# First recurrence tile without its seed: a bias operand in tanh, zeros from VectorE, and another order of the work

## The chip, the cores and the metric

The kernel runs on one core of one Trainium2 chip. The metric is the device time of one execution, in microseconds; lower is better. The kernel before has 146.02 us as the median of 3 runs (144.54 to 146.12).

## The reference

x holds 8 sequences of 128 steps with 128 features (1024 tokens). Two blocks follow each other. The first runs a recurrence over the steps and a mixture of 16 experts on its states:

```python
xW = x @ Wx + b                       # recurrence, over 128 steps, 8 sequences abreast
h_t = tanh(h_{t-1} @ Wh + xW_t)       # h_0 = cond
s = sigmoid(h @ Wg.T)                 # gate: 2 of 4 groups, 4 experts of these
w = top4(s) / sum(top4(s)) * 2.5
y = sum_e w_e * ((silu(h @ W1[e].T + b1[e]) * (h @ W3[e].T + b3[e])) @ W2[e].T + b2[e])
x = x + y
```

The second scales x by the condition, multiplies it by a 128x128 matrix with demodulation, and applies two linear layers with ternary weights and 8-bit rounding of each token (128 to 512 to 128, an exact gelu between them); x is added at the end. Outputs are compared at 1024 tokens by 128.

## The kernel before, in words

Tokens stand in the order of steps: tile i (128 tokens) is 16 steps of the recurrence, for 8 sequences. Step n of the recurrence (RNN n) is one float32 product of TensorE, 128 by 8 columns, into the step's place in a PSUM bank, and TANH n on ScalarE, which reads this place and writes the state into `hs`. A float32 product is two records in the trace, two passes. What the place holds before is the bias and the input product: VectorE copies the bias column into the bank (`first_seeded` for tile 0, `SEED` 0 and 1 for the others), and XIN i adds `Wx` times the inputs of tile i. Tile 0 lies in bank `m_ps`, tiles 1 to 7 in `rnn_ps`. XIN 1 to 7 must stand before step 16.

The start: GpSimd writes zeros into `warm_sb`. TensorE multiplies them into three banks, which marks these banks as written, so that later products with start=False accumulate; `marked` counts these. START_KEEPS further zero products follow, and then TensorE waits for `xw_in` (the first inputs and Wx) and `first_seeded`. In the first 12 steps two zero products of 512 columns (WARM) stand behind each step.

Everything else is in an order that `build_orders` works out when the program is built. It holds a table of operations with lengths, and for each engine picks the next one by rank plus `LIFT`; the constants `PE_SLIP`, `ACT_SLIP`, `KEEP_SLIP`, `MARGIN`, `RNN_START` say how far work may reach past the time at which a step of the recurrence is due. Where its plan has TensorE idle it writes a zero product of 256 columns (KEEP, KEEP_A) into the order. Each engine then runs its own list strictly as written, with waits on semaphores; a KEEP is executed whether or not there is a gap.

Names in the order: A and B are the first and third expert matrices of one expert (job j, 80 jobs over 5 chunks of tiles; for chunks of two tiles each is three passes of split operands, 256 columns, which need one record each), SILU on ScalarE and HIDDEN on VectorE finish a job, W weights it by the gate, Y sums the experts into `y_ps`, FIN opens and FIN_READ reads such a sum (sum 3 is that of tiles 4 and 5, sum 5 that of tile 7). Z, X, XO, AMAX1, SCALE1, RECIP1, ROUND1, Q, Q_READ, HP, HP_READ, GELU, AMAX2, ROUND2, T2, T2_READ, OUT, OUT_READ take each tile i through the second block. Here the stretch from RNN 0 to RNN 127 is called the recurrence, that from RNN 127 to the last Y (Y 95) the middle, and what follows the end.

```python
if kind == "RNN":
    ...
    pe.matmul(rnn_bank(n * BATCH, BATCH), wh_sb, prev, start=False, stop=True, ...)
```

Of the kernel before, what the change touches and what calls it, by code (L numbers as in the profile page):

```python
# [7 lines left out]
ACT = mybir.ActivationFunctionType  # L8
# [5 lines left out]
P = 128  # L14
BATCH = 8
# [3 lines left out]
STEPS_PER_TILE = P // BATCH  # L19
# [7 lines left out]
HIDDEN = 512  # L27
# [14 lines left out]
READ2_ON_DVE = (0, 4,)  # L42
# [5 lines left out]
START_KEEPS = 2  # L48
# [59 lines left out]
def weighted_on_dve(u):  # L108
# [13 lines left out]
RNN_START = 4.4  # L122
PE_SLIP, ACT_SLIP, KEEP_SLIP, MARGIN = 0.06, 0.05, 0, 0.05

LIFT = {
    "HIDDEN": 364, "W": -289, "Y": -133, "FIN": -106, "FIN_READ": -192, "XF": -44, "XT": 20, "XB":
    41, "GATE": 182, "SCORES": 270, "SCORES_READ": -36, "TANH_S": 252, "EXP": 369, "SIG1": 155,
# [9 lines left out]
TURNS = [(("W", 1), ("HIDDEN", 29)), (("HP", 2), ("Y", 59))]  # L137
# [158 lines left out]
def build_orders():  # L296
# [192 lines left out]
def adaln_ffn(nc, xw, hw, WgT, W1T, W3T, W2T, b1T, b3T, b2e,  # L489
              condT, Wc, F1T, F2T, fb1, fb2, we_dram, out):  # L490
    with ExitStack() as ctx:
# [6 lines left out]
        def sem(name):  # L498
            return ctx.enter_context(nc.semaphore(name))
# [3 lines left out]
        wx_sb, xT_sb = xw_sb[:, 0:P], xw_sb[:, P:P + TOKENS]  # L503
# [57 lines left out]
        first_seeded = sem("first_seeded")  # L561
# [164 lines left out]
        def _(pool):  # L726
# [8 lines left out]
            pool.memset(warm_sb[:], 0.0).then_inc(warm_ready, 1)  # L735
# [122 lines left out]
        def _(dve):  # L858
# [466 lines left out]
```

## Time and profile before

| | |
|---|---|
| median of 3 runs | 146.02 us (144.54, 146.02, 146.12) |
| the profiled execution | 144.6 us |
| its span in the trace | 142.8 us |
| TensorE busy, weight loads busy | 138.5 us, 127.5 us |
| VectorE, ScalarE, GpSimd busy | 109.8, 81.6, 18.1 us |
| last step of the recurrence | 91.6 us |

The span begins with the first instruction of the core and ends with the last; the execution's time has 1.8 us around it. The profiled execution lies near the lowest of the three runs, 1.4 us under their median. TensorE is busy in 97% of the span, but this counts products of zeros too, so it doesn't say how much of the work is needed.

### The profile page before, as it was taken

What the parts mean: (1) busy time and instruction counts of PE and PEld (TensorE: products, weight loads), DVE (VectorE), ACT (ScalarE), POOL (GpSimd) and SP (SyncE); (2) the same over time, 40 slices, a digit from 0 to 9 for tenths busy, and PEclk for the clock granted to TensorE, in tenths of its full rate; (3) what the DMA queues carried; (4) which work ended last, traced back from release to release, by engine and by line L of the source; (5) the groups of instructions that cost most, each with busy time, mean ns of one, the idle gap of its engine ahead of it and who ended that gap; (6) DMA issues with size and microseconds to landing.
All of it is one profiled execution on the core that took longest, in us unless ns stands there. A gap on an engine that the chain in (4) does not pass through costs nothing.

```text
span 142.8 us, 3536 instructions
## 1 busy us (share of the span) xinstructions
PE 138.5 (97%) x1110; PEld 127.5 (89%) x1110; DVE 109.8 (77%) x429; ACT 81.6 (57%) x276; POOL 18.1 (13%) x62
## 2 busy tenths in 40 slices
PE   6999999999999999999999999999999999999993
PEld 1557999999999899999999999889999887999982
DVE  4300599989996996389995489999785999888883
ACT  3122556457892466564265556697576204797861
POOL 3000300073000240000040000142010000210200
PEclk9999999999999999999999999999999999999999
DMA  2793960700008000692000590000059300000111
GB/s 56 287 418 79 215 264 19 268 21 0 0 25 270 7 0 5 133 378 84 2 5 5 181 394 17 0 5 0 0 114 344 141 0 2 5 18 0 41 37 55
DMA packets 6402, 13.90 MB, mean 97 GB/s; under 512 B 1424, under 2 KB 2928, under 8 KB 6000
## 3 DMA queue, kind: packets, MB, share of 16 engines
q1 hardware_dynamic: 6240, 13.61, 28.8%
q8 instruction: 9, 0.15, 0.4%
q10 hardware_dynamic: 144, 0.07, 0.2%
q14 instruction: 9, 0.07, 0.2%
HBM read 13.08 MB, written 0.59 MB: 96 GB/s over the span
## 4 chain that ended last, share of the span: by engine, by line
PE 83%; DVE 6%; DMA 5%; issue 3%; ACT 1%; SPq 0%; DVEq 0%
PE a L1128 19%; PE b L1128 18%; PE y_ps L1236 12%; PE rnn L1168 9%; PE y_ps L1140 4%; PE y_ps L1144 4%; DMA we_bc<-we_dram 3%; PE b L1236 3%; DVE hid L1034 2%; PE m_ps L1168 2%; DMA hw_sb<-hw 2%; PE a L1263 2%; PE rnn L1242 1%; DVE hid L1025 1%; PE rnn L1116 1%
## 5 line engine op out<-in xcount | busy, mean ns | idle before, releaser
L1025 DVE SCALAR_TENSOR_TENSOR hid<-b,b_sb,gate_u 128x256 f32<-128x256 f32 (+1 forms) x80 | 33.6, 427 | 9.0 <-PE b L1128 7.5
L786 ACT ACTIVATE hs<-rnn 128x8 f32<-128x8 f32 x112 | 19.8, 177 | 28.9 <-PE rnn L1168 28.1
L810 ACT ACTIVATE gate_u<-a,b_sb 128x256 f32<-128x256 f32 (+1 forms) x80 | 32.8, 428 | 4.8 <-PE a L1128 2.5
L1168 PEld LDWEIGHTS rnn<-hs,hw_sb 128*128 128x128 f32 x224 | 34.1, 190 | 1.2 <-ACT hs L786 0.2
L1168 PE MATMUL rnn<-hs,hw_sb 128*128 128x8 f32 x224 | 32.9, 219 | 0.0
L1236 PE MATMUL y_ps<-hid,w_sb 128*128 128x128 f32 (+1 forms) x160 | 31.7, 325 | 0.0
L1034 DVE TENSOR_TENSOR hid<-hid,we_bc 128x128 f32<-128x128 f32 (+1 forms) x96 | 26.9, 328 | 1.5 <-DMA we_bc<-we_dram 1.5
L1236 PEld LDWEIGHTS y_ps<-hid,w_sb 128*128 128x128 f32 x160 | 24.4, 191 | 1.3
L1128 PE MATMUL b<-hs_hi,w_lo 128*128 128x256 f32 x48 | 15.3, 319 | 0.0
L1128 PE MATMUL a<-hs_hi,w_lo 128*128 128x256 f32 x48 | 15.2, 316 | 0.0
L1128 PE MATMUL a<-hs_hi,w_hi 128*128 128x256 f32 x48 | 14.7, 307 | 0.0
L1128 PE MATMUL a<-hs_lo,w_hi 128*128 128x256 f32 x48 | 14.1, 295 | 0.0
L1128 PE MATMUL b<-hs_hi,w_hi 128*128 128x256 f32 x48 | 14.1, 294 | 0.0
L1128 PE MATMUL b<-hs_lo,w_hi 128*128 128x256 f32 x48 | 14.0, 291 | 0.0
L1128 PE MATMUL b<-hs,w_sb 128*128 128x128 f32 x64 | 13.8, 300 | 0.0
L1128 PE MATMUL a<-hs,w_sb 128*128 128x128 f32 x64 | 13.3, 292 | 0.0
L775 POOL TENSOR_SCALAR deq<-step,f_scale 128x1 f32<-128x1 f32 x16 | 4.9, 312 | 53.1 <-DVE step L1083 53.1
L987 DVE COPY scores<-m_ps 128x16 f32<-128x16 f32 x8 | 1.3, 167 | 11.5 <-PE m_ps L1186 11.5
L1128 PEld LDWEIGHTS a<-hs,w_sb 128*128 128x128 f32 x64 | 9.7, 192 | 0.0
L1128 PEld LDWEIGHTS b<-hs,w_sb 128*128 128x128 f32 x64 | 9.7, 192 | 0.0
L1128 PEld LDWEIGHTS a<-hs_hi,w_lo 128*128 128x128 f32 x48 | 9.1, 189 | 0.5 <-issue 0.2
L1128 PEld LDWEIGHTS b<-hs_hi,w_lo 128*128 128x128 f32 x48 | 9.1, 190 | 0.3 <-DVE hid L1025 0.2
(157 smaller groups left out, 253.4 us busy)
## 6 DMA issues: line engine op xcount, KB each, us to landing
we_bc<-we_dram SPq DMA_DIRECT2D x12, 512.0 KB, 5.5
we_bc<-we_dram SPq DMA_DIRECT2D x8, 256.0 KB, 3.8
w_sb<-W1T SPq DMA_DIRECT2D x1, 1024.0 KB, 5.3
w_sb<-W3T SPq DMA_DIRECT2D x1, 1024.0 KB, 7.3
w_sb<-W2T SPq DMA_DIRECT2D x1, 1024.0 KB, 8.7
out<-out_sb SPq DMA_DIRECT2D x8, 64.0 KB, 1.5
xw_sb<-xw SPq DMA_DIRECT2D x1, 448.0 KB, 3.1
f_sb<-F1T SPq DMA_DIRECT2D x1, 256.0 KB, 2.8
```

The source lines that it names most:

```text
L775: pool.tensor_scalar(deq[:, one], step[:, one], f_scale[:, which:which + 1], None, ALU.mult).then_inc(deq_ready[which], 1)
L786: act.activation(hs[:, cols], rnn_bank(n * BATCH, BATCH), ACT.Tanh).then_inc(h_ready, 1)
L810: act.activation(gate_u[:, n % U_RING, 0:w], a_ps[n % 2][:, 0:w], ACT.Silu, bias=b1_sb[:, e:e + 1]).then_inc(silu_ready, 1)
L1025: dve.scalar_tensor_tensor(out=hid[:, n % H_RING, 0:w], in0=b_ps[n % 2][:, 0:w], scalar=b3_sb[:, e:e + 1], in1=gate_u[:, n % U_RING, 0:w], ...
L1034: dve.tensor_tensor(values, values, weights, ALU.mult).then_inc(weighted_dve, 1)
L1116: pe.matmul(rnn_bank(i * P, P), wx_sb, xT_sb[:, tile_cols(i)], start=False, stop=False, skip_group_check=True)
L1128: ins = pe.matmul(ps[:, 0:w], left[:, ex], right[:, cols], start=(p == 0), stop=last)
L1140: pe.matmul(y_ps[:, 256:512], warm_sb[:, 0:P], warm_sb[:, 0:256], start=first, stop=False, skip_group_check=True)
L1144: pe.matmul(y_ps[:], warm_sb[:, 0:P], warm_sb[:], start=True, stop=False, skip_group_check=True)
L1168: pe.matmul(rnn_bank(n * BATCH, BATCH), wh_sb, prev, start=False, stop=True, skip_group_check=True).then_inc(z_ready, 1)
L1236: pe.matmul(sum_bank(m)[:, 0:SUMS[m][1] * P], w2_sb[:, expert_cols(e)], weighting(n)[0], start=False, stop=(e == EXPERTS - 1), skip_group_ ...
L1263: last = pe.transpose(banks[b][:, k * P:(k + 1) * P], hp[:, n, k * P:(k + 1) * P], ident[:])
```

## The change

The first tile gets no seed copy any more. XIN 0 starts its bank (start=True), so no zero product into `m_ps` is needed, and the first 16 tanh have the bias as their operand. The zeros are written by VectorE as its first instruction, no longer by GpSimd. Ahead of the first inputs stand two marking products, three wide zero products and one of 256 columns. The planner's constants, its `LIFT` table and `TURNS` are others, and so is the order of nearly everything; T2_READ 4 goes from VectorE to ScalarE.

```diff
-READ2_ON_DVE = (0, 4,)
+READ2_ON_DVE = (0,)
-START_KEEPS = 2
+START_KEEPS = 3
-RNN_START = 4.4
-PE_SLIP, ACT_SLIP, KEEP_SLIP, MARGIN = 0.06, 0.05, 0, 0.05
+RNN_START = 4.0
+PE_SLIP, ACT_SLIP, KEEP_SLIP, MARGIN = 0.25, 0, 0.16, 0.15
 LIFT = {
-    "HIDDEN": 364, "W": -289, "Y": -133, "FIN": -106, "FIN_READ": -192, "XF": -44, "XT": 20, "XB":
+    "HIDDEN": 321, "W": -280, "Y": -130, "FIN": -104, "FIN_READ": -145, "XF": -11, "XT": 16, "XB":
...
-TURNS = [(("W", 1), ("HIDDEN", 29)), (("HP", 2), ("Y", 59))]
+TURNS = [(("RECIP2", 2), ("Z", 4)), (("OUT_READ", 1), ("SCALE1", 4)), (("SCALE1", 3), ("W", 69)), (("W", 60), ("SCORES_READ", 7))]
...
-            pool.memset(warm_sb[:], 0.0).then_inc(warm_ready, 1)
...
-                    act.activation(hs[:, cols], rnn_bank(n * BATCH, BATCH), ACT.Tanh).then_inc(h_ready, 1)
+                    bias = {"bias": bias_col} if n < STEPS_PER_TILE else {}
+                    act.activation(hs[:, cols], rnn_bank(n * BATCH, BATCH), ACT.Tanh, **bias).then_inc(h_ready, 1)
...
+            dve.memset(warm_sb[:], 0.0).then_inc(warm_ready, 1)
             for t in (gmax, g_take):
...
-            dve.wait_ge(marked, 3)
+            dve.wait_ge(marked, 2)
             dve.wait_ge(rnn_in, 16)
-            dve.tensor_copy(rnn_bank(0, P), bias_col.broadcast_to([P, P])).then_inc(first_seeded, 1)
...
-                pe.matmul(rnn_bank(i * P, P), wx_sb, xT_sb[:, tile_cols(i)], start=False, stop=False,
+                pe.matmul(rnn_bank(i * P, P), wx_sb, xT_sb[:, tile_cols(i)], start=i == 0, stop=False,
...
-            for bank in (m_ps, *rnn_ps):
+            for bank in rnn_ps:
                 pe.matmul(bank[:], warm_sb[:, 0:P], warm_sb[:], start=True, stop=False, skip_group_check=True).then_inc(marked, 1)
             for _ in range(START_KEEPS):
                 keep_wide()
+            keep_warm(False, 0)
             pe.wait_ge(xw_in, 16)
-            pe.wait_ge(first_seeded, 1)
             rnn_inputs(0)
```

What the order makes of this on TensorE, at the steps 11 to 16 of the recurrence in the kernel before (L1168 is the step, L1144 the WARM product, L1116 is XIN, L1140 a KEEP, L1186 the gate's scores):

```order
L1168 MATMUL m_ps<-hs,hw_sb 128x8
L1144 MATMUL y_ps<-warm_sb 128x512 x2
L1168 MATMUL m_ps<-hs,hw_sb 128x8
L1116 MATMUL rnn0<-xw_sb 128x128 x2
L1168 MATMUL m_ps<-hs,hw_sb 128x8
L1116 MATMUL rnn0<-xw_sb 128x128
L1116 MATMUL rnn1<-xw_sb 128x128
L1168 MATMUL m_ps<-hs,hw_sb 128x8
L1116 MATMUL rnn1<-xw_sb 128x128 x2
L1168 MATMUL m_ps<-hs,hw_sb 128x8
L1116 MATMUL rnn1<-xw_sb 128x128
L1140 MATMUL y_ps<-warm_sb 128x256
```

The changed kernel at its steps 5 to 7 on TensorE, the same names one line higher:

```order
L1167 MATMUL m_ps<-hs,hw_sb 128x8
L1143 MATMUL y_ps<-warm_sb 128x512 x2
L1115 MATMUL rnn0<-xw_sb 128x128
L1167 MATMUL m_ps<-hs,hw_sb 128x8
L1143 MATMUL y_ps<-warm_sb 128x512
L1115 MATMUL rnn0<-xw_sb 128x128
L1143 MATMUL y_ps<-warm_sb 128x512
```

The same two rows of WARM with an XIN between them follow at steps 7 to 11. And the changed kernel from step 11 to step 13:

```order
L1167 MATMUL m_ps<-hs,hw_sb 128x8
L1143 MATMUL y_ps<-warm_sb 128x512
L1115 MATMUL rnn1<-xw_sb 128x128
L1143 MATMUL y_ps<-warm_sb 128x512
L1167 MATMUL m_ps<-hs,hw_sb 128x8
L1139 MATMUL y_ps<-warm_sb 128x256 x4
L1167 MATMUL m_ps<-hs,hw_sb 128x8
L1139 MATMUL y_ps<-warm_sb 128x256 x4
```

So the seven XIN have gone from steps 12 to 15, where they stood in place of WARM, to steps 5 to 11, where they stand beside it; four KEEP stand in each of steps 12 to 15.

The other place is behind the last Y. TensorE before, from the last two Y (L1236, bank b0) to X 7 (L1242); L1263 is T2, L1257 HP:

```order
L1236 MATMUL b0<-hid,w2_sb 128x128 x2
L1140 MATMUL y_ps<-warm_sb 128x256
L1263 MATMUL m_ps<-ident,hp 128x128 x4
L1263 MATMUL a0<-ident,hp 128x128 x4
L1257 MATMUL b1<-f1_q,qT 128x512
L1140 MATMUL y_ps<-warm_sb 128x256
L1242 MATMUL rnn1<-wc_sb,zT 128x128
```

TensorE in the changed kernel, the same place (L1280 is OUT):

```order
L1235 MATMUL b0<-hid,w2_sb 128x128 x2
L1262 MATMUL a0<-ident,hp 128x128 x4
L1139 MATMUL y_ps<-warm_sb 128x256 x4
L1256 MATMUL b1<-f1_q,qT 128x512
L1280 MATMUL m_ps<-f2_q,q2T 128x128 x4
L1262 MATMUL a1<-ident,hp 128x128 x4
L1241 MATMUL rnn1<-wc_sb,zT 128x128
```

One T2 has moved ahead of the last Y, three more KEEP, an OUT and another T2 have come before X 7.

## Rows read from the trace of the kernel before

**Rows 1.** Four stretches: length, busy us of PE, PEld, DVE, ACT, POOL; granted clock.

```profile
4.39:14.93 10.54, 10.54 (x73) 6.68 (x72) 0.48 (x1) 2.83 (x16) 0.00 (x0) 1.00 0.79 285
14.93:91.62 76.69, 76.52 (x659) 75.10 (x658) 64.84 (x261) 45.97 (x195) 10.99 (x31) 1.00 0.32 104
91.62:129.45 37.83, 37.56 (x266) 34.76 (x266) 32.60 (x130) 23.32 (x49) 4.69 (x17) 1.00 0.19 59
129.45:142.80 13.35, 11.00 (x112) 9.79 (x109) 9.54 (x31) 8.23 (x16) 1.10 (x4) 1.00 0.12 36
```

**Rows 2.** Timeline of the start: start us, us, engine, line, what.

```profile
0.79 0.07 DVE L869 MEMSET gmax<- 128x20 f32 x1 [0.79 <-PEq L1317]
...
1.30 0.61 PE L1148 MATMUL m_ps<-warm_sb 128*128 128x512 bf16 x1 [1.30 <-POOL warm_sb L735]
...
1.42 0.91 DVE L874 MEMSET weT<- 128x1024 f32 x1 [0.16 <-issue]
...
2.55 1.06 PE L1144 MATMUL y_ps<-warm_sb 128*128 128x512 bf16 x2
...
3.37 0.34 SPq L689 DMA_DIRECT2D xw_sb<-xw  x1
3.39 0.29 DVE L960 COPY m_ps<-hw_sb 128x128 f32<-128x128 f32 x1 [1.06 <-DMA hw_sb<-hw]
...
3.83 0.77 PE L1116 MATMUL m_ps<-xw_sb 128*128 128x128 f32 x2 [0.22 <-DVE m_ps L960]
```

**Rows 3.** Timeline of TensorE, steps 11 to 17 of the recurrence.

```profile
11.85 0.59 PE L1144 MATMUL y_ps<-warm_sb 128*128 128x512 bf16 x2
12.28 0.37 PE L1168 MATMUL m_ps<-hs,hw_sb 128*128 128x8 f32 x2
12.51 0.69 PE L1116 MATMUL rnn<-xw_sb 128*128 128x128 f32 x4
13.03 0.29 PE L1168 MATMUL m_ps<-hs,hw_sb 128*128 128x8 f32 x2
...
13.70 0.29 PE L1168 MATMUL m_ps<-hs,hw_sb 128*128 128x8 f32 x2
...
14.82 0.27 PE L1140 MATMUL y_ps<-warm_sb 128*128 128x256 bf16 x1
14.93 0.39 PE L1168 MATMUL rnn<-hs,hw_sb 128*128 128x8 f32 x2
```

**Rows 4.** Timeline: one tanh, and the next step's weight load.

```profile
8.76 0.18 ACT L786 ACTIVATE hs<-m_ps 128x8 f32<-128x8 f32 x1 [0.48 <-PE m_ps L1168]
...
8.98 0.30 PEld L1168 LDWEIGHTS m_ps<-hs,hw_sb 128*128 128x128 f32 x2 [0.31 <-ACT hs L786]
```

**Rows 5.** Groups of ScalarE by shape: busy us, mean ns of one.

```profile
L786 ACT ACTIVATE hs<-m_ps 128x8 f32<-128x8 f32 x16 | 2.8, 177 | 9.6 <-PE m_ps L1168 9.6
...
L836 ACT ACTIVATE qT<-m_ps,minus_magic 128x128 bf16<-128x128 f32 x6 | 2.2, 363 | 1.0 <-PE m_ps L1250 1.0
L832 ACT ACTIVATE x1b<-m_ps 128x128 f32<-128x128 f32 x8 | 2.2, 270 | 1.6 <-PE m_ps L1246 1.6
```

**Rows 6.** Timeline of TensorE where it waits, before FIN 1 and FIN 4.

```profile
46.54 0.39 PE L1168 MATMUL rnn<-hs,hw_sb 128*128 128x8 f32 x2
...
47.10 0.46 PE L1231 MATMUL y_ps<-weT,b2e_sb 128*128 128x128 f32 x2 [0.17 <-DVE x1T L1043]
...
119.76 0.46 PE L1231 MATMUL y_ps<-weT,b2e_sb 128*128 128x128 f32 x2 [0.27 <-DVE x1T L1043]
```

**Rows 7.** Timeline of the end.

```profile
130.76 0.39 PE L1242 MATMUL rnn<-wc_sb,zT 128*128 128x128 f32 x2
...
131.47 0.74 DVE L1096 SCALAR_TENSOR_TENSOR hp<-b,deq,fb_bc 128x512 f32<-128x512 f32 x1
...
133.49 0.48 ACT L823 ACTIVATE q_f<-o_sb,magic,inv_step 128x128 f32<-128x128 f32 x1
...
135.02 0.69 DVE L1077 TENSOR_SCALAR q2T<-a 128x512 bf16<-128x512 f32 x1 [0.25 <-PE a L1263]
```

More of the change, by code:

```diff
@@ L121 @@
 SEEN = 0.06
-RNN_START = 4.4
-PE_SLIP, ACT_SLIP, KEEP_SLIP, MARGIN = 0.06, 0.05, 0, 0.05
+RNN_START = 4.0
+PE_SLIP, ACT_SLIP, KEEP_SLIP, MARGIN = 0.25, 0, 0.16, 0.15
 LIFT = {
-    "HIDDEN": 364, "W": -289, "Y": -133, "FIN": -106, "FIN_READ": -192, "XF": -44, "XT": 20, "XB":
-    41, "GATE": 182, "SCORES": 270, "SCORES_READ": -36, "TANH_S": 252, "EXP": 369, "SIG1": 155,
[6 rows of a table removed]
-TURNS = [(("W", 1), ("HIDDEN", 29)), (("HP", 2), ("Y", 59))]
+    "HIDDEN": 321, "W": -280, "Y": -130, "FIN": -104, "FIN_READ": -145, "XF": -11, "XT": 16, "XB":
+    -3, "GATE": 186, "SCORES": 270, "SCORES_READ": -40, "TANH_S": 343, "EXP": 357, "SIG1": 176,
[6 rows of a table added]
+TURNS = [(("RECIP2", 2), ("Z", 4)), (("OUT_READ", 1), ("SCALE1", 4)), (("SCALE1", 3), ("W", 69)), (("W", 60), ("SCORES_READ", 7))]
 GATE_SHARED = (5, 9, 12)
@@ L300, in build_orders @@
     same = lambda kind, n: [(kind, n - 1)] if n else []
-    for kind, t in (("SEEDS", 3.6), ("X_IN", 7.5), ("MOE_IN", 12.0), ("L1_IN", 17.5), ("DOWN_IN", 20.5), ("START", RNN_START)):
+    for kind, t in (("SEEDS", 3.4), ("X_IN", 7.5), ("MOE_IN", 12.0), ("L1_IN", 17.5), ("DOWN_IN", 20.5), ("START", RNN_START)):
         put("DMA", kind, 0, 0.0, t)
@@ L560, in adaln_ffn @@
         warm_ready, marked, seeded = sem("warm_ready"), sem("marked"), [sem("seeded0"), sem("seeded1")]
-        first_seeded = sem("first_seeded")
         z_ready, h_ready = sem("z_ready"), sem("h_ready")
```

12 rows, old and new, of the table LIFT are left out of this document.

## The prediction

> **What bounds the kernel now.** I read the busy times of four stretches first [rows 1]. TensorE's matmul records fill all of steps 0 to 15 (10.54 of 10.54 us), 76.52 of 76.69 us of the rest of the recurrence and 37.56 of 37.83 us of the middle. In the end there is slack. That could be filler (products of zeros) that costs nothing, so I read how a step is paced. A step of the recurrence occupies TensorE for 0.23 us, two WARM take 0.43 us, and the next step starts right behind them: 0.66 us in all. A step with two XIN behind it is 0.67 us long (13.03 to 13.70), so an XIN, two passes, costs (0.67 - 0.23) / 2 = 0.22 us, and a KEEP costs 0.11 us [rows 3]. Nothing overtakes: TensorE runs its matmuls as written, and one more product behind a step delays the next step by its whole length as soon as the step is full.
>
> The other limit of a step is the round trip. A tanh starts at 8.76, takes 0.18, and the weight load of the next step, which had waited 0.31 us for it, starts at 8.98 [rows 4]. With the tanh 0.41 us behind the start of its product, the round trip is 0.655 us. Two WARM are of just that length. So a step lasts as long as the longer of its contents on TensorE and 0.655 us. Summed over steps 16 to 126 with these prices the old order gives 75.9 us, and the trace has 76.69 [rows 1]; the 0.8 us over are stalls, the largest before FIN 1: step 63 starts at 46.54, its product and the waiting FIN should be 0.24 us apart and are 0.56 us apart [rows 6].
>
> **The start.** TensorE starts on zeros at 1.30, when GpSimd has written them. VectorE's first instruction starts at 0.79; a memset takes it 0.07 us for 20 columns and 0.91 us for 1024, so 256 words take about 0.27 us: zeros at 1.06, TensorE at 1.11. The wide zero products stand (2.55 - 1.30) / 3 = 0.42 us apart in this stretch [rows 2]. Five wide ones and one of half the width end 5.5 x 0.42 = 2.31 us later, at 3.42. The first inputs are there by then, since SyncE, which waits for both transfers, goes on at 3.37. Before, XIN 0 stood behind the seed copy, which waited for its transfer (3.39 and 0.29 us), and started at 3.83 [rows 2]. I take 3.83 - 3.42: **-0.4 us**, bounds -0.5 and -0.2 (the inputs land later, or TensorE is still at the slow pace for longer, relative to the first step). The 0.42 us of a 512-column product against 0.215 us later is 1.2 against 2.4 GHz, though the row's granted clock says 1.00. The seed copies of the other tiles are far from being due. GpSimd loses a memset; it has nothing urgent.
>
> **Bias operand in 16 tanh.** The trace has no tanh with one. The nearest rows are two reads of the same 128x128 of `m_ps` by ScalarE: without a bias tensor 270 ns, with one 363 ns, 93 ns more; the plain tanh takes 177 ns [rows 5]. The bounds are 0 and 0.093 us for each. The tanh is in the round trip, ScalarE idles 0.48 us ahead of each [rows 4], and nothing can hide the extra behind an earlier instruction, so I take all of it: the round trip of steps 0 to 15 becomes 0.655 + 0.093 = 0.748 us. Steps 0 to 4 (two WARM) cost 5 x 0.093 = **+0.47 us**. Steps 12 to 15 (four KEEP, contents 0.66) go from 2.65 us in all to 4 x 0.748 = 2.99: **+0.34 us**.
>
> The Trainium skill speaks to this in "ScalarE: Activation LUTs", section "What ACT_TABLE_LOAD costs": a per-partition pointer operand adds about 93 ns to an ACTIVATE, and neighbouring ACTIVATEs overlap by about 93 ns. The first half is what the rows show; by the second the addition would vanish and the sum be 0.8 us lower. ScalarE isn't running back to back here, and I hold it against that.
>
> **XIN beside WARM.** Steps 5 to 11 now hold two WARM and an XIN: 0.23 + 0.43 + 0.22 = 0.88 us on TensorE, more than either round trip. Against 0.655 us that is 7 x 0.223 = **+1.56 us**. The seven XIN used to stand in place of WARM and cost nothing; the steps they left hold four KEEP each. The bounds are 7 x 0.093 = 0.65 (XIN hidden, only the longer round trip) and 1.6. Nothing gives this back, since the experts' work of tile 0 waits for tanh 15.
>
> Here another page says otherwise. The Trainium skill, "TensorE: Matmul & The Clock Gate", section "Back-to-back issue gap", gives about 131 ns for a 512-column and 81 ns for a 128-column product in a sustained stream of loads and matmuls. By that a step with WARM, XIN, WARM would be inside the round trip, and the term would be 0.65 us. The trace has 0.215 us for each WARM and 0.11 us for each pass of an XIN, and I go by it.
>
> **The rest of the recurrence and the middle.** Counted from the two orders behind step 15: KEEP 4 before and 11 now, KEEP_A 3 and 5, so nine fillers more, 9 x 0.109 = +0.98 us. They don't all cost: the old order has seven steps with one float32 product and a KEEP, a WT or KEEP_A alone, whose contents are 0.55 us against a round trip of 0.655; the new one has one such step. That gives back 6 x 0.1 = -0.6 us. Real work moves between the stretches: two wide Y and an HP into the recurrence, four passes of B out of it, which cancels in the sum of the two. One T2 (four passes at a KEEP's 0.11, +0.44 us) comes from the end, where it was covered by waiting, into the middle, where it is not. Together +0.98 - 0.6 + 0.44 = **+0.8 us**, bounds 0.3 and 1.2.
>
> **Stalls.** The old order has 0.8 us of them in the recurrence, and in the middle 0.8 us, half of it before FIN 4, which waits for FIN_READ 3 on VectorE [rows 6]. In the new order two fewer W stand ahead of FIN_READ 0, and WT 1 comes a step earlier; I take **-0.2 us**. What I can't read from an order is whether others come up: bounds -1.6 (all go) and +0.8.
>
> **The end.** Behind the last Y, X 7 comes 1.3 us later now (129.45 to 130.76) [rows 1, 7]. In the new order T2, four KEEP, HP, OUT and T2 stand between, 0.44 + 0.44 + 0.22 + 0.22 + 0.44 = 1.76 us: up to 0.45 us later. On the other side, the HP_READ of 0.65 us that delayed AMAX1 of the last tile (131.47) stands ahead of XO 7 and can run while X 7 is waited for; ROUND1 of the last tile, which stood behind a ROUND2 until 133.49, has it out of the way; and the T2_READ at 135.02 leaves VectorE for ScalarE [rows 7]. I take **-0.4 us**, bounds -0.9 and +0.6.
>
> **The sum.** -0.4 + 0.47 + 0.34 + 1.56 + 0.8 - 0.2 - 0.4 = +2.17 us. The profiled execution's 144.6 us becomes 146.8. It is one of the lower ones; two of the three shown are at 146.0 to 146.1. Set against the median, the forecast is 146.02 + 2.17 = 148.2 us, slower by 1.5%.
>
> **Rivals.** (a) Not slower by what can be told: the stalls go. The order is a new one from end to end, and 1.6 us of stalls stand in the old. If all of them go, the sum is 2.17 - 1.4 = +0.8 us, 146.8. It decides from 0.7 us of stalls gone, where the sum falls under 1%. For it: the largest waits are for VectorE's queue, whose order is what changed. Against: VectorE gets more to do ahead of FIN_READ 3, not less. Chance 0.15. (b) The XIN are hidden under the round trip: +1.26 us, 147.3. Every row of the recurrence speaks against it; chance 0.06. (c) The bias operand costs the tanh nothing: 2.17 - 0.81 = +1.36, 147.4; chance 0.08. (d) VectorE becomes the bound in the middle: between SPLIT 4 and FIN_READ 3 it has three W, a HIDDEN, a T2_READ and an OUT_READ more and six narrow W less, some 1.1 us, and FIN 4 waits for that. VectorE is idle 37.83 - 32.60 = 5.2 us there [rows 1], so it can mostly be taken up; +0.8 us more, 149.0, chance 0.13. (e) Faster: only if (a), (b) and (c) hold together and the end gains its bound; 0.04. (f) The change doesn't do what it says at the start, as when the first inputs land no earlier than XIN 0 started before: 148.6, inside the forecast's range. The forecast with (f) keeps 0.54.
>
> **Range and chances.** The likeliest case, (a) and (d) with the bounds of the small terms give 146.4 to 149.6; runs that fall to the lower level of the three shown (146.8) lie in it too. A measurement of this kernel tells no more than about 1% from no change. Slower by over 1%: most of 0.54 and (d), 0.67. Within 1%: (a), (b), (c), 0.29. Faster: 0.04.
>
> **What the changed profile would show.** XIN 0 starts near 3.4; tanh on `m_ps` with 270 ns where it had 177; steps 0 to 4 and 12 to 15 at 0.75 us and 5 to 11 at 0.88; step 16 at about 16.9 instead of 14.93; step 127 near 94.3 instead of 91.62; the last Y some 2.6 us later than before. The prediction is wrong if steps 5 to 11 stay under 0.75 us, if the tanh takes 177 ns, or if the last part from step 16 on is shorter than the 127.9 us it has now by over 1 us.

## The result and the profile after

| | before | changed |
|---|---|---|
| median (runs) | 145.68 us (20; 143.84 to 147.2) | 146.38 us (20; 145.48 to 153.2) |
| the profiled execution, its span | 144.6, 142.8 us | 145.64, 143.8 us |
| start of RNN 0 | 4.39 | 3.92 |
| RNN 0 to RNN 16 | 10.54 | 12.64 |
| RNN 16 to RNN 127 | 76.69 | 77.22 |
| the middle | 37.72 | 37.26 |
| the end | 13.44 | 12.80 |

The ratio of the changed kernel to the one before is 1.0104, 95% interval [1.0075, 1.0133]: slower by 1.0%. A ratio here leaves out executions over 1.5% above the fastest of their kernel (eight of 20 before and two of 20 changed here; below, half of e1 and of e8, nine of twelve of e9 and seven of 13 of e10), so the ratio of the medians of all executions stands beside it in the table below; by the medians the loss is 0.70 us, 0.5%. One execution of the changed kernel took 153.2 us with a mean granted clock of 0.954; the last experiments are about such executions. (The middle ends here with the start of the last pass of Y; [rows 1] are cut 0.1 us behind it.)

The same four stretches of the changed kernel, to be held against [rows 1]: length, busy us of PE, PEld, DVE, ACT, POOL, granted clock.

```profile
3.92:16.56 12.64, 12.64 (x88) 8.99 (x87) 0.80 (x2) 4.28 (x16) 0.00 (x0) 1.00 0.80 266
16.56:93.78 77.22, 77.22 (x668) 76.36 (x668) 63.56 (x259) 45.56 (x194) 10.62 (x31) 1.00 0.30 99
93.78:131.04 37.26, 37.09 (x269) 34.85 (x268) 32.29 (x132) 24.41 (x51) 4.70 (x17) 1.00 0.18 60
131.04:143.84 12.80, 10.46 (x106) 9.08 (x104) 8.41 (x30) 8.27 (x16) 1.13 (x4) 1.00 0.13 37
```

Two thirds of a microsecond are won at the end and half a one at the start; 2.1 us are lost in steps 0 to 15. The rest of the recurrence is 0.53 us longer and the middle 0.46 us shorter. These sum to +1.05 us. In steps 0 to 15 ScalarE's busy time has grown from 2.83 to 4.28 us for the same 16 tanh. The start in the timeline, against [rows 2]:

```profile
0.84 0.27 DVE L867 MEMSET warm_sb<- 128x256 uint32 x1 [0.84 <-PEq L1316]
...
1.17 1.03 PE L1147 MATMUL rnn<-warm_sb 128*128 128x512 bf16 x2 [1.17 <-DVE warm_sb L867]
...
3.49 0.63 PE L1115 MATMUL m_ps<-xw_sb 128*128 128x128 f32 x2
3.92 0.43 PE L1167 MATMUL m_ps<-hw_sb 128*128 128x8 f32 x2
4.21 1.01 PE L1143 MATMUL y_ps<-warm_sb 128*128 128x512 bf16 x2
5.01 0.43 PE L1167 MATMUL m_ps<-hs,hw_sb 128*128 128x8 f32 x2
5.30 0.61 PE L1143 MATMUL y_ps<-warm_sb 128*128 128x512 bf16 x2
5.80 0.39 PE L1167 MATMUL m_ps<-hs,hw_sb 128*128 128x8 f32 x2
```

XIN 0 starts with no wait behind the zero products. But step 0 is 1.09 us long, since its two WARM take 0.80 (4.21 to 5.01), 0.40 each, where in step 1 they take 0.50 together. That is the slow pace, 1.2 GHz against 2.4, reaching into the recurrence. It is read from the spacing of the products: the row of this stretch gives the granted clock as 1.00. In the profile of the kernel before step 0 was 0.68 us.

TensorE in steps 8 and 9, in the place of [rows 3], and ScalarE's groups of tanh, against [rows 5]:

```profile
9.73 0.28 PE L1167 MATMUL m_ps<-hs,hw_sb 128*128 128x8 f32 x2
9.87 0.38 PE L1143 MATMUL y_ps<-warm_sb 128*128 128x512 bf16 x1
10.08 0.38 PE L1115 MATMUL rnn<-xw_sb 128*128 128x128 f32 x2
10.30 0.38 PE L1143 MATMUL y_ps<-warm_sb 128*128 128x512 bf16 x1
10.52 0.28 PE L1167 MATMUL m_ps<-hs,hw_sb 128*128 128x8 f32 x2
...
14.32 0.39 PE L1167 MATMUL m_ps<-hs,hw_sb 128*128 128x8 f32 x2
14.56 0.60 PE L1139 MATMUL y_ps<-warm_sb 128*128 128x256 bf16 x4
15.06 0.39 PE L1167 MATMUL m_ps<-hs,hw_sb 128*128 128x8 f32 x2
```

```profile
L785 ACT ACTIVATE hs<-rnn 128x8 f32<-128x8 f32 x112 | 19.8, 177 | 31.4 <-PE rnn L1167 29.2
...
L785 ACT ACTIVATE hs<-m_ps,hw_sb 128x8 f32<-128x8 f32 x16 | 4.3, 267 | 9.8 <-PE m_ps L1167 9.8
```

A step with XIN beside two WARM is 0.79 us (9.73 to 10.52): the product 0.14, WARM 0.21, XIN 0.22, WARM 0.22. A step with four KEEP is 0.74 us, the round trip with the longer tanh (267 ns, where the plain one has 177); there the product and what follows are 0.24 us apart. In such a step the product's first weight load can only start when the tanh is done, at 14.32, together with the product's record. In the full step it starts at 9.58, 0.15 us before the product at 9.73, while a WARM still runs. So the product's own place in a full step is 0.14 us, and 0.23 us is what one sees in a step with slack.

The trace of the kernel before had this already. This row belongs between the last two products of [rows 3] (13.03 and 13.70):

```profile
13.18 0.69 PE L1116 MATMUL rnn<-xw_sb 128*128 128x128 f32 x4
```

The XIN stand 0.15 us behind their product there, and not 0.23.

The waits of [rows 6] and the end of [rows 7], in the changed kernel:

```profile
48.67 0.47 PE L1230 MATMUL y_ps<-weT,b2e_sb 128*128 128x128 f32 x2
...
121.73 0.46 PE L1230 MATMUL y_ps<-weT,b2e_sb 128*128 128x128 f32 x2 [0.17 <-DVE x1T L1042]
...
132.91 0.39 PE L1241 MATMUL rnn<-wc_sb,zT 128*128 128x128 f32 x2
...
134.62 0.49 ACT L822 ACTIVATE q_f<-o_sb,magic,inv_step 128x128 f32<-128x128 f32 x1
...
137.37 0.34 DVE L1107 SCALAR_TENSOR_TENSOR out_sb<-a,deq,x1b 128x128 f32<-128x128 f32 x1
```

FIN 1 no longer waits, FIN 4 waits 0.17 us after 0.27. X 7 stands 1.87 us behind the last pass of Y instead of 1.42 (the 1.3 of the prediction is taken from the later cut), but ROUND1 of the last tile follows X 7 after 1.71 us instead of 2.73: AMAX1 comes 0.91 us behind X 7 instead of 1.36, and ROUND1 no longer stands behind a ROUND2 on ScalarE.

### The profile page after: what moved, and what is told of

The parts are those of the page before. It is cut to its first block, busy times and chain, and to the rows that moved or that the text cites. A ratio compares the mean times of both kernels' runs of the same rounds, so it can differ in the third digit from the quotient of the medians.

```text
span 143.8 us, 3578 instructions
## 1 busy us (share of the span) xinstructions
PE 140.2 (97%) x1132; PEld 130.7 (91%) x1132; DVE 107.1 (74%) x428; ACT 83.8 (58%) x277; POOL 17.3 (12%) x61
## 4 chain that ended last, share of the span: by engine, by line
PE 90%; DVE 6%; issue 2%; DVEq 0%
PE a L1127 21%; PE b L1127 19%; PE y_ps L1235 13%; PE rnn L1167 10%; PE y_ps L1139 6%; PE y_ps L1143 5%; PE b L1235 2%; DVE hid L1033 2%; PE m_ps L1167 2%; PE a L1262 2%; PE m_ps L1185 1%; PE rnn L1115 1%; DVE hid L1024 1%; PE y_ps L1230 1%; PE rnn L1241 1%
## 5 line engine op out<-in xcount | busy, mean ns | idle before, releaser
L809 ACT ACTIVATE gate_u<-a,b_sb 128x256 f32<-128x256 f32 (+1 forms) x80 | 33.4, 427 | 3.9 <-PE a L1127 1.9
L1235 PE MATMUL y_ps<-hid,w_sb 128*128 128x128 f32 (+1 forms) x160 | 33.0, 321 | 0.0
L1127 PE MATMUL a<-hs_hi,w_lo 128*128 128x256 f32 x48 | 16.6, 346 | 0.0
L1127 PE MATMUL a<-hs_hi,w_hi 128*128 128x256 f32 x48 | 15.4, 321 | 0.0
L1127 PE MATMUL a<-hs_lo,w_hi 128*128 128x256 f32 x48 | 14.9, 311 | 0.0
L1127 PE MATMUL b<-hs_hi,w_lo 128*128 128x256 f32 x48 | 14.5, 302 | 0.0
L1127 PE MATMUL a<-hs,w_sb 128*128 128x128 f32 x64 | 12.7, 283 | 0.0
L1139 PE MATMUL y_ps<-warm_sb 128*128 128x256 bf16 x73 | 11.8, 274 | 0.0
L785 ACT ACTIVATE hs<-m_ps,hw_sb 128x8 f32<-128x8 f32 x16 | 4.3, 267 | 9.8 <-PE m_ps L1167 9.8
L1143 PE MATMUL y_ps<-warm_sb 128*128 128x512 bf16 x27 | 9.9, 424 | 0.0
```

What stands on the lines that cost most here:

```text
L809: act.activation(gate_u[:, n % U_RING, 0:w], a_ps[n % 2][:, 0:w], ACT.Silu, bias=b1_sb[:, e:e + 1]).then_inc(silu_ready, 1)
L1127: ins = pe.matmul(ps[:, 0:w], left[:, ex], right[:, cols], start=(p == 0), stop=last)
L1139: pe.matmul(y_ps[:, 256:512], warm_sb[:, 0:P], warm_sb[:, 0:256], start=first, stop=False, skip_group_check=True)
L1235: pe.matmul(sum_bank(m)[:, 0:SUMS[m][1] * P], w2_sb[:, expert_cols(e)], weighting(n)[0], start=False, stop=(e == EXPERTS - 1), skip_group_ ...
```

## The experiments

All twelve in one table, with the changed kernel and the one before. Ratios are to the kernel before, in runs on the same chip; the column behind them has the ratio of the medians of all executions. The other columns are from the one profiled execution of each, in us, from the starts of the steps.

| kernel | ratio, 95% | medians | RNN 0 | step 0 | 1-4 | 5-11 | 12-15 | RNN 16 to the end |
|---|---|---|---|---|---|---|---|---|
| before | |  | 4.39 | 0.68 | 2.62 | 4.59 | 2.65 | 127.86 |
| changed | 1.0104 [1.0075, 1.0133] | 1.0048 | 3.92 | 1.09 | 3.03 | 5.63 | 2.88 | 127.29 |
| e1 new order, old start | 1.0109 [1.0039, 1.0178] | 1.0161 | 4.32 | 1.09 | 3.45 | 5.61 | 2.54 | 131.53 |
| e2 new start, old order | 1.003 [0.9995, 1.0066] | 1.0013 | 3.92 | 1.09 | 3.19 | 5.22 | 2.98 | 127.17 |
| e3 changed, XIN late | 1.003 [0.9997, 1.0063] | 1.0016 | 3.92 | 1.09 | 2.93 | 5.22 | 3.00 | 127.31 |
| e4 = e1, XIN late | 1.0005 [0.9967, 1.0042] | 0.9963 | 4.43 | 1.07 | 2.54 | 4.59 | 2.76 | 127.12 |
| e5 changed, once more | 1.0051 [0.9998, 1.0104] | 1.0020 | 3.92 | 0.87 | 2.91 | 5.63 | 2.88 | 127.74 |
| e6 FIN_READ 0 earlier | 1.0077 [1.0024, 1.0129] | 1.0041 | 4.38 | 1.09 | 4.37 | 4.62 | 2.65 | 128.61 |
| e7 three edits on e4 | 1.0038 [0.998, 1.0097] | 1.0023 | 4.41 | 1.09 | 4.37 | 4.50 | 2.76 | 127.49 |
| e8 before, one WARM | 0.9959 [0.9877, 1.0042] | 1.0014 | 4.36 | 0.65 | 2.64 | 4.59 | 2.65 | 127.76 |
| e9 e4, one WARM | 0.9907 [0.9848, 0.9966] | 1.0033 | 4.32 | 0.70 | 3.83 | 5.96 | 2.76 | 127.15 |
| e10 e2, one WARM | 1.0034 [0.9965, 1.0103] | 1.0087 | 3.92 | 0.79 | 3.19 | 5.23 | 2.99 | 134.38 |
| e11 before, weights late | 1.0613 [1.0548, 1.0678] | 1.0629 | 4.46 | 1.09 | 2.55 | 4.59 | 2.65 | 135.40 |
| e12 e11 with zero products | 1.0252 [1.0193, 1.0312] | 1.0225 | 4.39 | 0.93 | 2.54 | 4.58 | 2.65 | 130.13 |

### The two halves of the change: e1 and e2

e1 is the kernel before with the planner's numbers of the changed one; e2 is the changed kernel with those of before.

```diff
--- e1: against the kernel before (e2: the same lines back, in the changed kernel)
-READ2_ON_DVE = (0, 4,)
+READ2_ON_DVE = (0,)
-RNN_START = 4.4
-PE_SLIP, ACT_SLIP, KEEP_SLIP, MARGIN = 0.06, 0.05, 0, 0.05
+RNN_START = 4.0
+PE_SLIP, ACT_SLIP, KEEP_SLIP, MARGIN = 0.25, 0, 0.16, 0.15
...
```

> The kernel before with the new planner constants, LIFT, TURNS and READ2_ON_DVE, but with the old start: seed copy of tile 0 on VectorE, plain tanh, zeros by GpSimd. Theory A (two prices in the first 16 steps: a bias operand lengthens the round trip to 0.75 us, and an XIN beside two WARM makes TensorE's contents 0.79 us; behind step 16 the new order is shorter by 0.6 us): tanh at 177 ns, steps 0 to 4 at 0.655, steps 5 to 11 at 0.79 (7 x 0.135 = +0.95), steps 12 to 15 at 0.66; step 16 at 15.9 (before: 14.93), span 143.1, +0.3 us against before. Theory B (the bias operand is the whole loss, the XIN cost nothing where the round trip is short): step 16 at 14.9, span 142.2, 0.6 us under before. Theory C (the new order as such is worse, through its 24 more fillers): span 143.8 or more.

> The changed kernel with the old planner constants, LIFT, TURNS and READ2_ON_DVE: the new start and the bias operand, with the old order behind them. Theory A: tanh 267 ns on the first tile, 16 steps at 0.75 us, step 16 at 16.2 (before 14.93), and 127.9 us behind it as before: span 144.1, +1.3 us against before. Theory B (bias is the whole loss): the same here. Theory C (the order is what costs): about the time of before or 0.4 us under it.

e1 has the XIN beside WARM with the plain tanh, and steps 5 to 11 still take 5.61 us, 1.02 more than before: the step is bound by its contents, 0.79 to 0.80 us, and the bias has no part in it. e2 has its steps at 0.745 us from step 2 on, 0.09 over the plain round trip: steps 5 to 11 take 5.22, which is 4.59 + 7 x 0.09. So the start and the bias operand alone cost 0.3% by the ratio (its interval just holds 1) and 0.1% by the medians, and the order alone 1.1% and 1.6%. In steps 5 to 11 the two costs don't add: the bias operand alone costs 0.63 us there (e2), the XIN beside WARM alone 1.02 us (e1), both together 1.04 us. The profiled execution of e1 is one with its clock at half for 6.8 us; its last column says nothing of the order.

### XIN back in steps 12 to 15: e3 and e4

```diff
 ORDERS = build_orders()
+def xin_late():
+    steps, out = {12: [1, 2], 13: [3, 4], 14: [5, 6], 15: [7]}, []
...
+        if kind == "XIN":
+            continue
...
+            out += [("XIN", i) for i in steps.get(n, [])]
```

e3 is this on the changed kernel, e4 on e1; XIN take the place of the four KEEP in steps 12 to 14 and of two of the four in step 15.

> The changed kernel with XIN 1 to 7 taken from steps 5 to 11 and put behind steps 12 to 15 (two each, then one), in place of all KEEP of steps 12 to 14 and two of those of step 15; nothing else differs. Theory A: steps 5 to 11 fall from 0.79 to the round trip of 0.748 only, since the bias operand now sets them: step 16 at 16.27 instead of 16.56, 0.3 us under the changed kernel. Theory C (fillers cost where they stand): 14 fewer KEEP at 0.11 make it 1.5 us faster than the changed kernel.

> The first of these kernels (new order, old start, plain tanh) with the XIN moved to steps 12 to 15 as well. Theory A: steps 0 to 11 at 0.655, step 16 at 14.9 as before, and the 0.6 us that the new order is shorter behind step 16 remain: span 142.2, 0.6 us (0.4%) under before, the fastest of the four. Theory C: not faster than before, since the new order's fillers behind step 16 and its end cost more than they give.

Steps 5 to 11 fall from 5.63 to 5.22 us with the bias operand (0.41 us) and from 5.61 to 4.59 without (1.02 us). Part of it comes back in steps 12 to 15, which get longer by 0.12 and 0.22 us, so that 0.29 us remain in e3 and 0.80 in e4. The ratios fall from 1.0104 and 1.0051 (the two measurements of the changed kernel) to 1.003, and from 1.0109 to 1.0005. By the medians e3 is at 1.0016, where the two measurements have 1.0048 and 1.0020, so its gain in time is not clear of their spread. With the plain tanh the place of the XIN is the largest single cost; beside the bias operand most of it is hidden, since that alone makes the steps 0.745 us.

e2 and e4 also give the cleanest view of the rest of the order: neither waits before FIN 1, and both run at clock 1.00. The three stretches behind step 16, e2 (old order) first:

```profile
16.40:92.68 76.28, 76.28 (x659) 75.03 (x658) 64.83 (x261) 45.96 (x195) 10.97 (x31) 1.00 0.28 99
92.68:130.14 37.46, 37.38 (x265) 34.73 (x265) 32.49 (x130) 23.33 (x49) 4.69 (x17) 1.00 0.17 60
130.14:143.58 13.44, 11.10 (x113) 9.91 (x111) 9.64 (x31) 8.23 (x16) 1.10 (x4) 1.00 0.12 35
```

The same of e4 (new order):

```profile
15.38:92.42 77.04, 77.04 (x669) 76.18 (x668) 63.51 (x259) 45.70 (x194) 10.62 (x31) 1.00 0.29 101
92.42:129.72 37.30, 37.13 (x270) 34.90 (x269) 32.31 (x132) 24.50 (x51) 4.72 (x17) 1.00 0.17 60
129.72:142.51 12.79, 10.46 (x106) 9.07 (x104) 8.41 (x30) 8.28 (x16) 1.14 (x4) 1.00 0.13 37
```

The recurrence gets 0.76 us longer with ten more matmul records, the middle 0.16 and the end 0.65 shorter: -0.05 us in all.

### The changed kernel again: e5

No edit; it was run beside e6 to e8.

> The changed kernel itself, unchanged, to have it beside the next ones and to see another execution of it. Theory A: ratio to before 1.005 to 1.010; steps of the first tile 0.746 and 0.79 us again. What may differ between executions is when TensorE's pace changes (5.37 us after the span's start in the first trace of it, 4.61 in that of before), by up to some 3 us, with 0.35 to 0.44 us for each step that is still at the slow pace, and the wait for the broadcast weights before FIN 1.

The ratio is 1.0051 here, by the medians 1.0020; the interval overlaps that of the first measurement only in part of it. Whether the change costs over or under 1% is not decided by the two. Steps 5 to 15 are as they were to 0.01 us; step 0 is 0.87 instead of 1.09 us, since the full pace came sooner. One execution of six took 155.28 us at a mean clock of 0.944.

### FIN_READ 0 earlier, and a version put together: e6 and e7

```diff
+    order.remove(key)
+    order.insert(order.index(ahead_of), key)
...
+earlier("DVE", ("FIN_READ", 0), ("W", 20))
```

e6 does this on VectorE in the kernel before. e7 is e4 with the same edit, and without the KEEP of steps 18, 25 and 46.

> The kernel before with FIN_READ 0 moved from behind W 22 to ahead of W 20 in VectorE's order. Theory D (stalls: TensorE's wait before FIN 1, 0.3 us in the trace of before and 1.6 us in that of the new order with the old start, is FIN_READ 0 queued behind a W that waits for the second quarter of the broadcast weights): the wait is gone whatever the transfer does, 0.3 us faster on the mean (ratio 0.998), and the slowest runs come down. Rival: W 16 to 19 or Y 16 need the same transfers and the wait only moves to Y 16: no change.

> New order, old start, plain tanh, XIN at steps 12 to 15, FIN_READ 0 ahead of W 20, and the single KEEP of steps 18, 25 and 46 left out of full steps. Theory A: each of the three steps falls from 0.779 to 0.67, 0.33 us in all, on top of the 0.6 us that the new order is shorter behind step 16: about 1.0 us under before in a trace at the same pace change, ratio 0.993 to 0.996. Rival (what is saved before a stall comes back in it): ratio 1.000 as in the fourth kernel.

In e6 the wait didn't go: the row of FIN 1 has 0.16 us, where it had 0.17. W 16 to 19, which still stand ahead of FIN_READ 0, waited 1.04 us for the transfer of the weights into we_bc. But when they were done, FIN_READ 0 (x1T) still waited, for TensorE's Y:

```profile
48.84 0.29 DVE L1053 TENSOR_TENSOR x1T<-y_ps,xw_sb 128x128 f32<-128x128 f32 x1 [0.79 <-PE y_ps L1246]
```

So in this profile neither the W behind FIN_READ 0 nor the transfer was what ended last, and the theory that the order on VectorE makes the wait is not supported. In e7 the three KEEP gave less than expected: step 18 fell from 0.78 to 0.67 us, step 25 from 0.70 to 0.67, step 46 was at 0.67 already, and waits around FIN 1 took this back (127.49 us from RNN 16 on, against 127.12 in e4). What e6 and e7 show besides is the slow pace: in both profiled executions steps 0 to 4 take 1.09 us each, 5.46 instead of 3.3 us. The edits can't be the reason in e6: nothing ahead of W 20 has moved, and FIN 1 stands at 49 us. Behind step 16 its profile is 0.75 us longer than that of the kernel before; why is open. Neither ratio is better than that of the kernel without the edit.

### One WARM instead of two in steps 0 to 3: e8, e9, e10

If a slow step costs 1.09 us because it holds two WARM, one WARM should make it cheaper.

```diff
+for n in (1, 3, 5, 7):
+    ORDERS["PE"].remove(("WARM", n))
```

> The kernel before with one WARM instead of two behind each of steps 0 to 3. Theory E (at the slow pace two zero products of 512 columns, 0.43 us each, make a step 1.09 us; with one the round trip sets it): no step over 0.75 us at the start, so the mean falls by 0.3 to 0.6 us and the spread of the runs, which comes from when the pace changes, narrows. Rival: with less for TensorE to do the pace changes later or falls back, and it is slower by 1 us or more.

> The order of e4 (new planner constants, old start, XIN back in steps 12 to 15), with one WARM instead of two in each of steps 0 to 3; nothing of the result is left out. Theory (a step at the slow pace is 1.093 us long because two WARM of 0.43 us stand behind a product of 0.23 us, and the round trip waits): where TensorE is at the slow pace in steps 0 to 3, a step with one WARM takes 0.66 to 0.76 us, so step 4 starts up to 4 x 0.35 = 1.4 us earlier and the median is 0.3 to 0.8 us under e4's, since the pace changes inside these steps in part of the executions only. At the full pace the steps are 0.655 us as before and nothing is gained. Rival (fewer products put the change of pace off): slow steps follow, with two WARM each, from step 4 on, and what was gained in steps 0 to 3 is given back; the median is that of e4 within 0.3 us or above it. Against the kernel before: 0.994 by the theory, 1.000 by the rival.

> The new start and the bias operand with the old order (as e2), with one WARM instead of two in steps 0 to 3; nothing of the result is left out. e2 had step 0 at 1.094 us and step 1 at 0.907, and the bias operand adds 0.09 us to each of 16 steps. Theory: step 0 and step 1 come to some 0.75 to 0.85 us, step 16 starts at about 15.9 instead of 16.40, and the ratio to the kernel before falls from 1.003 to 1.000. Rival (fewer products put the change of pace off): two or more later steps take 1.093 us, step 16 stays at 16.4 or later and the ratio at 1.003 or above.

e8 had the full pace from step 0 on in its profiled execution and says nothing of slow steps; at the full pace one WARM costs and gains nothing in these steps (step 0 at 0.65 us, steps 1 to 4 at 2.64), and by the medians e8 is at 1.0014. e9 does show them (timeline of TensorE):

```profile
5.02 0.59 PE L1193 MATMUL m_ps<-hs,hw_sb 128*128 128x8 f32 x2
5.47 0.59 PE L1169 MATMUL y_ps<-warm_sb 128*128 128x512 bf16 x1
5.88 0.59 PE L1193 MATMUL m_ps<-hs,hw_sb 128*128 128x8 f32 x2
...
8.85 0.43 PE L1193 MATMUL m_ps<-hs,hw_sb 128*128 128x8 f32 x2
9.14 1.01 PE L1169 MATMUL y_ps<-warm_sb 128*128 128x512 bf16 x2
9.95 0.43 PE L1193 MATMUL m_ps<-hs,hw_sb 128*128 128x8 f32 x2
...
12.90 0.32 PE L1193 MATMUL m_ps<-hs,hw_sb 128*128 128x8 f32 x2
13.08 0.59 PE L1169 MATMUL y_ps<-warm_sb 128*128 128x512 bf16 x2
```

A slow step with one WARM is 0.86 us (step 0 took 0.70), not 0.66 to 0.76 as the theory had it. And the four are followed by four more slow steps (1.25 us, then 1.09 to 1.10), up to step 7; the full pace comes at 12.5 us, later than in any other profile. Step 16 starts at 17.57, against 15.38 in e4. The twelve executions fall into two groups: three at 143.99 to 144.20, and nine at 146.44 to 147.06 us. The median is 146.54, against 144.62 for e4 on another chip, where the kernel before had 145.15 and not 146.07. By medians e9 is at 146.54 / 146.07 = 1.003, not at 0.991. So the rival (one WARM puts the full pace off) fits what was seen, and the theory fails in its gain. The rival isn't shown by it, though: with two WARM the full pace came late as well in e6 and e7 (9.9 us), and ten of the 23 executions of the kernel before on e9's chip lie at 146.22 us or above. e10's profile had step 1 at 0.96 and the rest at 0.745, with step 16 at 16.12 and not at 15.9; its median is 147.34 (13 runs, 144.99 to 152.29), the worst of the three. Its profile has one slow step and not two or more, as the rival had it, but the theory's gain isn't there either. No version was shown to beat the kernel before: e4 is level with it.

### Where the executions above 150 us come from: e11 and e12

The profiled executions of e1 (150.35 us) and e10 (152.29 us) were of this kind. In both, TensorE had waited for FIN_READ 0, in e10 at FIN 1 and in e1 at a KEEP just ahead of it, and the granted clock went to half 0.9 us (e10) and 2 us (e1) behind the wait. TensorE's timeline of e10 there, and the windows:

```profile
49.03 0.46 PE L1234 MATMUL y_ps<-weT,b2e_sb 128*128 128x128 f32 x2 [0.91 <-DVE x1T L1046]
```

```profile
44.00:49.97 5.97, 5.06 (x46) 4.78 (x45) 3.96 (x20) 1.79 (x10) 0.00 (x0) 1.00 0.59 167
49.97:63.62 13.65, 13.65 (x68) 13.65 (x67) 7.31 (x41) 5.12 (x20) 2.29 (x8) 0.50 0.00 0
63.62:70.00 6.38, 6.38 (x57) 6.38 (x57) 2.79 (x8) 3.93 (x15) 0.00 (x0) 1.00 0.51 168
```

68 matmul records fit into 13.65 us at half the clock, where 57 fit into 6.38 at the full one. In e1 the wait was 1.12 us long by its row, where the expectation below has 1.4:

```profile
50.07 0.28 PE L1140 MATMUL y_ps<-warm_sb 128*128 128x256 bf16 x1 [1.12 <-DVE x1T L1043]
```

Was the wait the cause, or beside it? e11 makes the transfer late on purpose, in the kernel before, which had never shown such an execution. e12 has zero products where TensorE would wait.

```diff
--- e11: against the kernel before
+                    if n == 1:
+                        sp.dma_start(late_sb[:], Wc).then_inc(late_in, 16)
+                        sp.wait_ge(late_in, 16)
                     for q in range(4):
--- e12: against e11
+at = ORDERS["PE"].index(("FIN", 1))
+last = max(k for k in range(at) if ORDERS["PE"][k][0] == "KEEP_A")
+ORDERS["PE"][at:at] = [ORDERS["PE"][last]] * 16
```

> The kernel before with one further transfer of 64 KB into a spare tensor, waited for by SyncE, ahead of the transfer of the second chunk's weights into we_bc; nothing of the result is left out. It makes the transfer about 2 us later, and with it the wait of FIN 1, which is 0.3 us long in the kernel before and was 1.4 us in the one profiled execution of e1 that had its clock at 0.5 afterwards (52.04 to 58.87 us) and 0.9 us in that of e10 (49.97 to 63.62 us). Theory (the executions above 150 us come from a gap on TensorE of about 1 us or more in the recurrence, after which the granted clock halves for some us): FIN 1 waits for 1.5 to 2.5 us, the clock falls to 0.5 within some 4 us after it in most executions, and the median is 5 to 8 us above the kernel before, 151 to 154 us. Rival (the clock falls for reasons outside the program, and the gap was beside it): the median is only 1.5 to 2.3 us above the kernel before, 147.5 to 148.5, with the clock at 1.0.

> As e11_late_weights, with 16 further zero products of 256 columns (1.74 us at 0.109 each) ahead of FIN 1, so that TensorE multiplies where it would wait. Theory (TensorE's idleness is what halves the clock): FIN 1 waits for 0 to 0.7 us, the clock stays at 1.0, and the median is 1.5 to 2.5 us above the kernel before, 147.5 to 148.5, although more products run than in e11. Rival A (it is the late transfer or the time of the chip, not TensorE's idleness): the clock falls as often as in e11 and the two medians agree within 1 us. Rival B (more products raise the load, and the load is what halves the clock): e12 is no faster than e11 or slower.

e11 took 154.28 us in the median (six runs, 152.54 to 185.3), and all six had a mean clock of 0.767 to 0.966. Its timeline of TensorE at FIN 1, and its windows:

```profile
46.97 0.39 PE L1173 MATMUL rnn<-hs,hw_sb 128*128 128x8 f32 x2
49.41 0.46 PE L1236 MATMUL y_ps<-weT,b2e_sb 128*128 128x128 f32 x2 [2.05 <-DVE x1T L1048]
```

```profile
44.00:49.95 5.95, 3.90 (x35) 3.62 (x35) 2.83 (x14) 1.47 (x7) 0.00 (x0) 1.00 0.59 179
49.95:60.19 10.24, 10.24 (x51) 10.24 (x50) 5.76 (x37) 3.49 (x14) 2.28 (x8) 0.50 0.00 1
60.19:66.00 5.81, 5.81 (x54) 5.81 (x53) 3.20 (x10) 4.00 (x15) 0.00 (x0) 1.00 0.09 20
```

e12 took 148.43 us (147.04 to 149.06), with 16 more products to run, and its clock was at 0.999 or 1.0 in all six. The same place in e12:

```profile
46.70 0.39 PE L1178 MATMUL rnn<-hs,hw_sb 128*128 128x8 f32 x2
46.95 1.91 PE L1207 MATMUL a<-warm_sb 128*128 128x256 bf16 x16
48.70 0.46 PE L1241 MATMUL y_ps<-weT,b2e_sb 128*128 128x128 f32 x2
```

FIN 1 stands behind the sixteen with no wait. The transfer is made late by the same lines in both kernels, and both ran on the same chip. So it is TensorE's idleness at this place that brings the half clock, and not the transfer, the chip or the number of products: rivals A and B are out. The fillers take 1.75 us (46.95 to 48.70), and with that counted e12 is 5.85 us faster than e11 in the median.

A wait alone doesn't do it everywhere. The same trace of e11 has another, 1.16 us long and so longer than that of e10, and the clock stays at 1.00 behind it:

```profile
118.47 0.39 PE L1133 MATMUL b<-hs_hi,w_lo 128*128 128x256 f32 x1 [1.16 <-DVE hid L1030]
```

```profile
118.48:130.00 11.52, 11.52 (x70) 10.28 (x71) 11.26 (x43) 3.74 (x8) 0.00 (x0) 1.00 0.18 74
```

e12 has one of 0.84 us at 112.13, again with the clock at 1.00. What makes the difference is open. That the executions of 153.2 and 155.28 us, of which there is no profile, had such a wait is likely by their mean clocks (0.954 and 0.944) and not shown.

## Why the prediction came out as it did

Forecast: 148.2 us, +2.17 us or 1.5% over the kernel before; measured +1.0%, and +0.5% in the second measurement (by the medians +0.5 and +0.2%). The two profiles differ by +1.05 us. Direction and mechanism held; the sum was too high by about 0.7 to 1.9 us. The median of 20, 146.38 us, lies at the lower edge of the range (146.4); the forecast was set against 146.02 us, the median of three, and 20 gave 145.68. The 0.67 for "slower by over 1%" is neither borne out nor refuted. By its own steps:

- **The start.** Predicted: zeros at 1.06, XIN 0 at 3.42, a gain of 0.4. Measured: the memset 0.27 us as estimated, XIN 0 at 3.49, RNN 0 earlier by 0.47. What the step lacked is what comes behind it: in the profiles of the changed kernel step 0 took 1.09 and 0.87 us, where 0.75 was expected, so 0.34 and 0.12 us of the gain go back in slow WARM. I had named this as a bound for the gain and not put it in. It is no mark of the new start, though: with the old start and two WARM step 0 took 1.07 to 1.09 us in e1, e4, e6, e7 and e11 and 0.93 in e12. The one profile of the kernel before, with 0.68, is the exception.
- **The bias operand.** Predicted 93 ns for each tanh and 0.748 us for the round trip; measured 267 against 177 ns, and 0.745. Right, and rival (c) is out. The sentence of the Trainium skill (in "ScalarE: Activation LUTs", "What ACT_TABLE_LOAD costs") on the pointer operand agrees with the 90 ns here; the overlap of neighbouring ACTIVATEs doesn't appear, since each tanh stands alone behind its wait. Steps 12 to 15: predicted 2.99 us, measured 2.88.
- **XIN beside WARM.** Here lies the largest error of one term: "0.23 + 0.43 + 0.22 = 0.88 us on TensorE". Measured 0.79, so 5.63 instead of 6.14 us for the seven steps, and the term is 1.04 us instead of 1.56. The 0.23 us for the product was read off a step with slack, where the product's weight load isn't hidden; in a full step it is 0.14, and the row at 13.18 had that before. Nor are two WARM "of just that length": a plain step holds 0.57 us in 0.655. e1 shows that the 0.79 us is contents alone, e3 that moving the XIN gives 0.41 us back in these steps. The 131 ns of the Trainium skill for a 512-column product, in "TensorE: Matmul & The Clock Gate", "Back-to-back issue gap", is not what the full steps show (0.21 to 0.22 us), and rival (b) is out, though the step came closer to its 0.748 than to my 0.88.
- **The rest of the recurrence, the middle and the stalls.** Predicted +0.8 without the stalls; e4 against e2, neither with a wait before FIN 1, gives +0.76 - 0.16 = +0.60. The term was in its bounds. The -0.2 for stalls was too small: the two stretches from step 16 to the last Y differ by only +0.53 - 0.46 = +0.07 us in the profiles of before and after, which leaves -0.53 for stalls. Nor does the reason given hold: the old order in e2 has no wait before FIN 1 either, and its two stretches are 0.67 us shorter than those of the kernel before with the same order. The waits before FIN 1 go in part with the transfer's own length, 3.6 to 5.1 us from issue to landing in the profiles: 3.6 in e2, 3.9 in the kernel before, and 5.1 in e1 and 4.7 in e10, where the long waits were. But e5 has 4.6 us and no wait there.
- **The end.** Predicted -0.4, measured -0.64 (13.44 to 12.80): the later X 7 costs 0.45, as forecast, and ROUND1 comes 1.0 us sooner behind it.
- **Rival (d)**, VectorE as the bound before FIN 4: the wait there is 0.17 us, after 0.27 before. Out.

With these sizes the sum is -0.47 + 0.41 (step 0) + 0.41 (steps 1 to 4) + 1.04 + 0.23 + 0.6 - 0.53 - 0.64 = +1.05 us, the difference of the two spans. Without the 0.41 for step 0, which the kernel before mostly has too, +0.64 us are left, near the +0.70 of the medians; that is an estimate from one profile of each. Against the forecast, steps 5 to 11 give 0.52 us less, the rest of the recurrence with the middle and the stalls 0.53 less and the end 0.24 less, and steps 0 to 4 give 0.35 more. Part of the difference between 1.0104 and 1.0051 goes with the measure (the medians have 1.0048 and 1.0020); the rest is open. e2's 1.003 is less than its profile gives (142.8 to 143.6 us of span, 0.6%), and this fits the same: the profile of the kernel before is one with no slow step.

## What to carry to other kernels

Price an instruction from rows where its engine has no slack: the distance to the next row in a step that waits contains the wait. Filler products in a serial chain are free only up to the round trip, so real products belong in the place of fillers and not beside them. Where TensorE may wait for a transfer of varying length in the middle of dense work, fillers ahead of the wait can keep the clock up: 1.75 us of them kept six executions of six from losing 6 us more. They pay where the wait is the rule. In the kernels here without the late transfer 5 executions of 111 were of this kind; at some 6 us each that is 0.3 us on the mean, less than such fillers cost.

## What the runs showed of the hardware that I had not expected

- **A wait of 0.9 to 2 us on TensorE in the recurrence was followed by half the clock.** 0.91 us of waiting in e10, 1.12 in e1 and 2.05 in e11 came before 13.65, 6.83 and 10.24 us at 1.2 GHz; in e12 the wait was filled and the clock stayed at 1.0 six times of six. A wait of 1.16 us later in e11 had no such effect. Without the late transfer such executions were 5 of 111 over the changed kernel and e1 to e10 (mean clock under 0.99: changed, e1, e5, and two of e10) and none of 94 of the kernel before. Why that one is spared is open: its order at FIN 1 is also that of e10.
- **The time of the full pace varies from execution to execution**, and with it the time. In the profiles TensorE's products run at the slow pace until 4.6 us in the kernel before and 9.9 us in e6, whose first 40 us are the same program, and 12.5 us in e9. Five slow steps cost 5 x (1.093 - 0.655) = 2.2 us. That would be most of the spread of 143.84 to 147.2 of the kernel before, of which there is one profile. The Trainium skill, in "TensorE: Matmul & The Clock Gate", "What's actually happening", calls the number of slow products run-variable and its cost under 1% of a typical span; here it is up to 1.5%, more than this change.
- **A slow step with one WARM takes 0.86 us, with two 1.09**, and with one the full pace came later in nine executions of twelve of e9, if the group at 146.44 to 147.06 us is that of its profile (146.53 us).
